# A vision-transformer kernel on eight cores: one wide matmul for each maximum, an earlier first image, a new instruction order

## The diff under test

The two key stacks of an item become one tile, so that a unit's maxima come from one matmul of 396 columns instead of two of 198. The convolution's weights are loaded by two transfers instead of six and are issued ahead of the second half of the first image; the first image comes in two halves, each with a semaphore of its own. The two biases that are spread over 99 partitions move from ScalarE's queue to the sync queue, behind the third image. The order of the steps is changed on all engines, all through the kernel; the first part of it is shown.

```diff
-    C.kst = [[sb(f"kst{q}{j}", [128, PAIRS, NTP], F32R) for j in range(2)] for q in range(STACKS)]
+    C.kst = [sb(f"kst{q}", [128, 2, PAIRS, NTP], F32R) for q in range(STACKS)]
...
-    def load_convolution():
-        sp.wait_ge(set_up, W_ZERO)
-        cw = A["L0_tok_conv_w"].rearrange("(c r x) d -> c r x d", c=3, x=PT)
-        for half in range(2):
-            for c in range(3):
-                sp.dma_start(w[RIGHT * half + c:RIGHT * half + RW:3, :, :], cw[c, :, HP * half:HP * half + HP, :])\
-                  .then_inc(conv_in, 16)
+    def load_convolution(half):
+        if half == 0:
+            sp.wait_ge(set_up, W_ZERO)
+        cw = A["L0_tok_conv_w"].rearrange("(c r x) d -> r c x d", c=3, x=PT)
+        sp.dma_start(w[RIGHT * half:RIGHT * half + RW, :, :], cw[:, :, HP * half:HP * half + HP, :]).then_inc(conv_in, 16)
...
+        load_rows(n, 0, GRID, loaded[n])
+
+    def load_rows(n, low, high, landed):
         for c in range(3):
...
+            sp.dma_start(img[n % BUFS][c:RW:3, low:high, :],
+                         A["x"][n, c, :, :].rearrange("(g r) w -> r g w", r=PT)[:, low:high, :]).then_inc(landed, 16)
+
+    def load_first_image(half):
+        load_rows(0, 7 * half, 7 * half + 7, rest_loaded if half else loaded[0])
...
     def right_halves(n):
-        act.wait_ge(loaded[n], 48)
...
         for c in range(2):
+            act.wait_ge(rest_loaded if n == 0 and c == 1 else loaded[n], 48)
...
         if n == 0 and c == 0:
-            pe.wait_ge(conv_in, 96)
+            pe.wait_ge(conv_in, 32)
...
-def load_row_biases(act, C, A):
+def load_row_biases(sp, C, A):
...
-        for j in range(2):
-            mm = pe.matmul(max_bank[u % 2][0:CP, j * NTP:(j + 1) * NTP],
-                           qst[q4][0:GUARD, g, c_ * CP:(c_ + 1) * CP], kst[q4][j][0:GUARD, g, :],
-                           start=True, stop=True)
-        mm.then_inc(max_sum, 1)
+        pe.matmul(max_bank[u % 2][0:CP, 0:2 * NTP], qst[q4][0:GUARD, g, c_ * CP:(c_ + 1) * CP], kst[q4][0:GUARD, :, g, :],
+                  start=True, stop=True).then_inc(max_sum, 1)
...
             def _(sp):
                 load_first_qkv(sp, C, A)
-                M.load_image(0)
-                M.load_convolution()
-                for u in range(1, 4):
-                    M.load_image(u)
+                M.load_convolution(1)
+                sp.wait_ge(M.gap_zero, 1)
+                M.load_first_image(0)
+                M.load_convolution(0)
+                M.load_first_image(1)
+                M.load_image(1)
+                M.load_image(2)
+                load_row_biases(sp, C, A)
+                M.load_image(3)
...
             def _(pe):
+                M.embed(0, 0)
+                M.turn_small()
+                M.embed(0, 1)
                 M.spread_tokens()
-                M.turn_small()
-                M.embed(0, 0)
-                M.embed(0, 1)
-                M.tree_round(0)
                 M.embed(1, 0)
                 L.turn_first(0)
+                M.tree_round(0)
                 L.project_in(0)
+                M.embed(1, 1)
                 M.tree_round(1)
-                M.embed(1, 1)
+                M.embed(2, 0)
                 M.tree_round(2)
-                M.embed(2, 0)
                 M.embed(2, 1)
```

More of the change, by code:

```diff
@@ L1599, in _ @@
                 L.store_guard(15)
-                for u in range(0, 4):
+                for u in range(0, 3):
                     X.spread_shares(u)
-                for u in range(0, 4):
+                X.store(0)
+                X.spread_shares(3)
+                for u in range(1, 4):
                     X.store(u)
@@ L1717, in _ @@
                 M.zero_gap(0)
+                M.zero_keys(0)
+                M.zero_gap(2)
+                M.position_and_cls()
                 M.walk_tokens()
-                M.zero_gap(2)
+                M.first_turned_weights()
+                M.add_position(0)
                 M.copy_small()
-                M.position_and_cls()
+                L.first_statistics(0)
+                L.first_norm(0)
                 M.tree_matrices()
[L1723 to L1726, removed]
+                M.zero_keys(1)
+                M.powers_of_p()
+                M.add_position(1)
                 M.copy_known(0)
-                L.first_norm(0)
-                M.powers_of_p()
-                M.zero_keys(1)
+                L.low_parts(0)
+                M.copy_known(1)
+                L.first_statistics(1)
                 M.zero_keys(2)
-                M.copy_known(1)
-                L.low_parts(0)
-                M.add_position(1)
+                L.first_norm(1)
                 M.copy_known(2)
-                L.first_statistics(1)
-                L.first_norm(1)
+                M.add_position(2)
                 L.maximum(0, 0)
                 L.maximum(0, 1)
-                M.add_position(2)
-                for u in range(2, 5):
+                M.copy_known(3)
+                for u in range(2, 6):
                     L.maximum(0, u)
-                M.copy_known(3)
-                L.maximum(0, 5)
                 L.values_with_bias(0)
                 L.maximum(0, 6)
+                M.copy_known(4)
                 L.maximum(0, 7)
@@ L1776, in _ @@
                 L.first_norm(4)
+                L.maximum(3, 0)
                 L.softmax_divided(1)
-                L.maximum(3, 0)
+                L.maximum(3, 1)
                 L.attention_residual(1)
-                L.maximum(3, 1)
                 L.maximum(3, 2)
+                L.maximum(3, 3)
                 L.second_norm(1)
-                L.maximum(3, 3)
+                L.maximum(3, 4)
                 L.low_parts(4)
-                for u in range(4, 8):
+                for u in range(5, 8):
                     L.maximum(3, u)
@@ L1820, in _ @@
                 L.first_norm(7)
+                L.maximum(6, 0)
                 L.softmax_divided(4)
-                L.maximum(6, 0)
+                L.maximum(6, 1)
                 L.attention_residual(4)
-                L.maximum(6, 1)
                 L.maximum(6, 2)
+                L.maximum(6, 3)
                 L.second_norm(4)
-                L.maximum(6, 3)
+                L.maximum(6, 4)
                 L.low_parts(7)
-                for u in range(4, 7):
-                    L.maximum(6, u)
+                L.maximum(6, 5)
                 L.values_with_bias(6)
+                L.maximum(6, 6)
+                M.text_rows()
                 L.maximum(6, 7)
@@ L1837, in _ @@
                 L.softmax_divided(5)
+                L.maximum(7, 1)
                 L.attention_residual(5)
-                L.maximum(7, 1)
                 L.maximum(7, 2)
+                L.maximum(7, 3)
                 L.second_norm(5)
+                L.maximum(7, 4)
                 L.low_parts(8)
-                for u in range(3, 7):
-                    L.maximum(7, u)
+                L.maximum(7, 5)
+                L.maximum(7, 6)
                 L.values_with_bias(7)
@@ L1855, in _ @@
                 L.second_norm(6)
-                L.maximum(8, 3)
                 L.low_parts(9)
-                L.maximum(8, 4)
-                L.maximum(8, 5)
+                for u in range(3, 7):
+                    L.maximum(8, u)
                 L.values_with_bias(8)
-                L.maximum(8, 6)
                 L.maximum(8, 7)
@@ L1866, in _ @@
                 L.maximum(9, 0)
+                L.softmax_divided(7)
                 L.maximum(9, 1)
-                L.softmax_divided(7)
                 L.maximum(9, 2)
-                L.maximum(9, 3)
                 L.attention_residual(7)
-                L.maximum(9, 4)
-                L.maximum(9, 5)
+                for u in range(3, 6):
+                    L.maximum(9, u)
+                L.second_norm(7)
+                L.maximum(9, 6)
                 L.values_with_bias(9)
-                L.maximum(9, 6)
                 L.maximum(9, 7)
-                L.second_norm(7)
                 L.low_parts(10)
@@ L1880, in _ @@
                 L.first_statistics(11)
+                L.maximum(10, 0)
                 L.softmax_divided(8)
-                L.maximum(10, 0)
                 L.first_norm(11)
@@ L1887, in _ @@
                 L.second_norm(8)
+                L.maximum(10, 3)
                 L.low_parts(11)
-                for u in range(3, 8):
+                L.values_with_bias(10)
+                for u in range(4, 8):
                     L.maximum(10, u)
-                L.values_with_bias(10)
                 L.mlp_residual(8)
@@ L1902, in _ @@
                 L.low_parts(12)
-                for u in range(4, 7):
-                    L.maximum(11, u)
+                L.maximum(11, 4)
+                L.maximum(11, 5)
                 L.values_with_bias(11)
+                L.maximum(11, 6)
                 L.maximum(11, 7)
@@ L1908, in _ @@
                 L.first_statistics(13)
+                L.softmax_divided(10)
```

(60 more changed lines are left out.)

811 lines of the change are left out of this document (401 added, 410 removed).

## The program it belongs to

```python
patches = patches_of(x)                        # 32 images, 14 x 14 patches of 3 * 16 * 16
h = concat([cls, patches @ conv_w + conv_b]) + pos_embed       # [32, 197, 128]
for i in range(4):
    y = layernorm(h, ln1_w[i], ln1_b[i])
    q, k, v = heads(y @ qkv_w[i] + qkv_b[i])   # 8 heads of 16
    attn = softmax(einsum('bhnd,bhmd->bhnm', q, k) * scale, axis=-1)
    h = h + (heads_together(attn @ v) @ proj_w[i] + proj_b[i])
    y = gelu(layernorm(h, ln2_w[i], ln2_b[i]) @ fc1_w[i] + fc1_b[i])
    h = h + (y @ fc2_w[i] + fc2_b[i])
h = layernorm(h, norm_w, norm_b)
h = concat([h, tree_positions(x_txt, p)], axis=1)              # 197 + 77 rows
h = h + joint_attention_and_mlp(layernorm(h))
h = h + mixture_of_8_experts_top_2(layernorm(h))
```

## Where the time went without the edit

| | |
|---|---|
| time, median of 3 runs | 378.69 us (374.81 to 379.85) |
| profiled execution, its own time | 377.07 us |
| span of the slowest core in it | 375.3 us |
| TensorE matmul (PE) busy | 326.5 us, 87% |
| VectorE (DVE) busy | 273.9 us, 73% |
| ScalarE (ACT) busy | 209.9 us, 56% |
| GpSimd (POOL) busy | 108.3 us, 29% |

### One profiled run, no edit

The page is one execution under the profiler, slowest core; times in us unless marked ns, Lnnn a source line. Parts: engine busy times, 40 slices in busy tenths (PEclk is TensorE's granted clock), DMA queues, the critical chain, the costliest instruction groups (busy, mean ns, idle before and its releaser), DMA issues.

```text
span 375.3 us, 8335 instructions; the slowest of 8 cores (364.6 to 375.3 us)
## 1 busy us (share of the span) xinstructions
PE 326.5 (87%) x3007; PEld 272.2 (73%) x3007; DVE 273.9 (73%) x937; ACT 209.9 (56%) x431; POOL 108.3 (29%) x199
## 2 busy tenths in 40 slices
PE   0599999989997898797798798998898999999995
PEld 0589875867786577676677576786676799898994
DVE  8635655867775687557678767968867789999993
ACT  2126152777794788777578577686734234524341
POOL 8100002421322123033253523474763502010000
PEclk9999896899998999899899999999999999999998
DMA  4962822432253331111121112000000303031400
GB/s 92 185 93 73 229 69 69 145 93 76 71 152 86 104 79 37 41 46 42 49 67 39 35 61 68 1 3 2 1 2 1 122 1 121 2 121 23 130 16 17
DMA packets 31427, 25.00 MB, mean 67 GB/s; under 512 B 6154, under 2 KB 30067, under 8 KB 30873
## 3 DMA queue, kind: packets, MB, share of 16 engines
q1 hardware_dynamic: 30390, 23.88, 23.5%
q10 hardware_dynamic: 995, 0.58, 0.6%
HBM read 14.01 MB, written 0.60 MB: 39 GB/s over the span
## 4 chain that ended last, share of the span: by engine, by line
PE 35%; DVE 16%; SPq 13%; issue 13%; DMA 9%; ACT 7%; POOL 6%; DVEq 0%; POOLq 0%; ACTq 0%
SPq L522 7%; DMA kst<-att_parts 7%; PE bank L1456 5%; PE bank L1465 5%; SPq L515 4%; PE bank L781 4%; PE bank L346 3%; PE bank L1216 3%; PE bank L800 2%; PE bank L821 2%; PE bank L768 2%; DVE att_negm L589 2%; DMA emb_w<-in_L_tok_conv_w_dram 2%; DVE att_xm L665 2%; PE bank L840 2%
## 5 line engine op out<-in xcount | busy, mean ns | idle before, releaser
L589 DVE TENSOR_REDUCE att_negm<-bank 99x2 f32<-99x394 f32 x128 | 69.1, 561 | 25.4 <-PE bank L781 24.3
L695 ACT ACTIVATE att_E<-bank 99x396 f32<-99x396 f32 (+1 forms) x128 | 58.8, 499 | 23.8 <-PE bank L768 22.0
L781 PE MATMUL bank<-kst,qst 112*99 112x198 f32 x256 | 52.6, 302 | 12.3 <-DMA kst<-att_parts 10.5
L781 PEld LDWEIGHTS bank<-kst,qst 112*99 112x99 f32 x256 | 36.4, 181 | 21.8 <-DMA kst<-att_parts 13.3
L768 PE MATMUL bank<-qst,kst 114*99 114x198 f32 (+1 forms) x256 | 47.3, 286 | 0.6 <-ACT att_E L695 0.4
L768 PEld LDWEIGHTS bank<-qst,kst 114*99 114x99 f32 (+1 forms) x256 | 33.9, 176 | 4.8 <-ACT att_E L695 2.6
L546 POOL TENSOR_TENSOR att_ve<-att_mv,eps 99x2 f32<-99x2 f32 x16 | 3.2, 197 | 97.2 <-DVE att_mv L603 97.2
L800 PE MATMUL bank<-att_E,vblk 98*32 98x198 f32 (+1 forms) x512 | 28.8, 342 | 1.7 <-ACT att_E L695 1.5
L800 PE MATMUL bank<-att_E,oblk 98*32 98x198 f32 (+1 forms) x512 | 28.5, 340 | 0.0
L346 PE MATMUL bank<-emb_w,emb_img 112*98 112x128 f32 x128 | 23.6, 345 | 3.7 <-DMA emb_w<-in_L_tok_conv_w_dram 3.5
L346 PEld LDWEIGHTS bank<-emb_w,emb_img 112*98 112x98 f32 x128 | 22.7, 263 | 4.0 <-DMA emb_w<-in_L_tok_conv_w_dram 3.5
(11 more groups left out here) (218 smaller groups left out, 814.7 us busy)
## 6 DMA issues: line engine op xcount, KB each, us to landing
qst<-att_parts SPq DMA_DIRECT2D x48, 99.0 KB, 2.6
kst<-att_parts SPq DMA_DIRECT2D x96, 49.5 KB, 2.3
tail_spread<-weights_dram SPq DMA_DIRECT2D x4, 1096.0 KB, 5.6
emb_img<-in_x_dram SPq DMA_DIRECT2D x12, 196.0 KB, 5.8
tail_ew<-in_L_ffn_w_dram SPq DMA_DIRECT2D x1, 1024.0 KB
tail_ew<-in_L_ffn_w_dram SPq DMA_DIRECT2D x2, 512.0 KB
layers_w_qkv<-in_L_tok_qkv_w_dram SPq DMA_DIRECT2D x1, 576.0 KB
layers_fc<-in_L_tok_fc_w_dram SPq DMA_DIRECT2D x1, 512.0 KB
```

Source lines behind the costliest of these rows:

```text
L589: dve.tensor_reduce(negm[p][:, c_, g::PAIRS], src, AX.X, ALU.max, negate=True).then_inc(maxed, 1)
L695: act.activation(E[c_][0:nk, g, :, :], score_bank[u % 2][0:nk, 0:2 * NTP].rearrange("p (j t) -> p j t", j=2), ACT.Exp, scale=HD ** -0.5).t ...
L781: mm = pe.matmul(max_bank[u % 2][0:CP, j * NTP:(j + 1) * NTP], qst[q4][0:GUARD, g, c_ * CP:(c_ + 1) * CP], kst[q4][j][0:GUARD, g, :], star ...
```

## Timing with the edit

New time over old: 0.9657, so faster.

| | before | after |
|---|---|---|
| time, median of 10 runs | 377.8 us | 364.3 us |
| span of the slowest core in the profiled execution | 375.3 us | 362.9 us |
| TensorE matmul (PE) busy | 326.5 us, 87% | 323.1 us, 89% |
| VectorE (DVE) busy | 273.9 us | 265.6 us |
| ScalarE (ACT) busy | 209.9 us | 210.7 us |

The ratio is 0.9657 (95% interval 0.961 to 0.9703): the change makes the kernel 3.4% faster, about 13 us. In some executions, whatever the kernel, the cores of one die show a lower granted clock and the time is some per cent longer (one here, of 387.2 us); ratios and averages leave these out.

A forecast was written before the change was run, and what follows sets the result against it. The prediction took TensorE's instruction stream to bound the kernel (matmuls busy 173.44 of 195 us between 60 and 255 us). Its sum was 378.7 - 6 - 3.5 - 0.5 = 368.7, say 369 us, between 362 and 377.

The forecast's parts named there:

- the merge: Maxima on TensorE: one matmul per unit loads weights once; 128 units save 10 us, counted as 6 us after losses.
- the earlier start: Kernel start: spread biases and half an image leave the first embedding's way, 4 us at 177 GB/s; 3.5 us kept.
- the new order: All engines: moved steps counted as a gain of 0.5 us, with large doubt.
- 0.08 us a unit: Maxima on TensorE: saving per unit, from a pair's 0.25 us against 0.165 us for 396 columns.
- don't shrink: TensorE's 10.5 us of waits for the stacking DMAs were claimed to stay, losing part of the 10 us saved.
- The merged matmul's slot: Maxima on TensorE: 396 columns at 2.4 GHz were taken as 0.165 us.
- out of the way: Kernel start, full DMA engines: about 0.4 MB of biases and 0.3 MB of image no longer delay the first embedding, 4 us.
- The rival in the prediction: TensorE's freed slots become longer stack and maxima waits, and a misfitted order outweighs the start: 381 us; no separate chance given.
- Its second half: All engines: an order fitted to other durations than the chip's costs more than the start gives; part of the 381 us.

## Looking back

### Why the prediction was right, and where its sum was wrong

The prediction said 369 us (362 to 377) and faster by over 2% at 0.60. The kernel takes 364.3 us against 377.8, so the direction and the range hold. The terms of the sum were 6 us for the merge, 3.5 us for the earlier start and 0.5 us for the new order. Measured, the merge is worth about 5 us alone and 1 to 2 us on top of the new order, the new loads nothing in the old order (the old loads under the new order were not tried), and the order 9 us. That 369 us came as near as it did is luck in part: two terms that were too large in the finished kernel made up for part of one that was far too small.

**The main cause is the new order of the steps.** With the merge and the new loads kept and the old order put back on all engines, the kernel took 373.1 us (ratio 0.9911 to the kernel before on the same chip), against 364.3 us (0.9657). With the old order up to the first two items and the new one from there on it took 365.1 us (0.9672), and with the new order only from the joint attention on 369.9 us (0.9836). So about 3 us come from the tail, 5 to 6 us from the layers, and none that can be resolved from the start. The prediction counted 0.5 us for the order "with large doubt"; this is the term that failed. It gave no working for it. The profile it had would have supported more: TensorE idled for 21.6 of the 195 us in the layers, in waits for key stacks, normalised rows and exponentials, and waits are what an order can move.

**What the order does there.** On average over the eight cores the items 5 to 8 take 48.5 us in the new order and 52.0 us in the old one with the same loads and the same merge, and the tail takes 102.2 instead of 105.1 us. On a core at a granted clock of 1.00 in both, against the kernel with the merge alone, TensorE is busy for 44.7 and 44.6 us in the items 5 to 8, but idle for 3.8 us instead of 6.0. Over the whole kernel it is not the key stacks that are waited for less (5.3 us in the new order, 5.8 in the old: less in the items 5 to 8, more in the items 9 to 12), but the rows that VectorE normalises (5.3 us, 9.3 in the old). Which swapped steps do this was not isolated, for the order acts as a whole: with the new order on TensorE, VectorE and ScalarE and the old one on the sync engine and GpSimd the kernel took 382.3 us, slower than before (378.5), and with the mirror image 377.4 us, slower than with the old order on all five (ratios 0.9973 and 0.9911). In the first, ScalarE stood for 5.51 us on the experts' weights, which its new order wants one item earlier than the old order of the transfers brings them.

**The merge (6 us forecast).** Alone it brings the kernel before from 377.2 to 372.1 us (ratio 0.9831). Undone in the kernel after, it costs 1.4 us by the medians and 2.3 by the ratios (365.7 against 364.3; ratios 0.9717 and 0.9657, with intervals that overlap). One weight load less a unit and 128 matmuls instead of 256 did come, but the forecast's way to its 6 us did not hold: 0.08 us a unit, less what waits for the stacks that "don't shrink" would swallow. Where no wait comes between, the next matmul starts 0.275 us after a pair begins and 0.265 us after a merged one in the old order, and 0.268 and 0.260 us in the new one: 0.01 us a unit, about 1 us in all. The merged matmul's slot, put at the 0.165 us of its columns, was mis-sized, for 0.18 us are reached only behind another score matmul, and behind the products with the values it is 0.26 us. The waits, for their part, did shrink: from 8.7 to 5.6 us for the key stacks on average over the eight cores with the merge alone. In the new order they are 5.2 us without the merge and 5.3 us with it, so there the merge has nothing left to shorten; that fits with its being worth less there. Why the merge shortens them was not tried.

**The earlier start (3.5 us forecast).** The first embedding starts at 10.8 us instead of 17.4 (the slowest cores; 9.9 to 12.3 and 15.2 to 17.5 us over all eight), more than was forecast, but VectorE's first maximum starts at 41.8 us instead of 38.0 on average over the cores. Two things take the lead back:

- The first image is in h at 19.3 us instead of 23.8, but its statistics also need the class rows, a transfer of 2 KB. It is issued at 13.0 us on ScalarE's queue and lands only at 23.9 us, behind the images and the two spread biases that the change has put on the sync engine's queue. Before, the same statistics started at 24.3 us with no wait. The forecast took the biases "out of the way" and did not ask in whose way they now were. With the biases issued behind the fourth image the statistics started at 20.7 us on that core, the first maximum at 38.6 us on average, and the kernel took 362.0 us (ratio 0.9623 against 0.9657, intervals that overlap). The Trainium skill, "DMA: Bandwidth & Descriptors", section "Issuing engines are not separate DMA queues", says that transfers issued by different engines run on the same 16 DMA engines and interleave. The trace agrees that they share them: the DMA share is 1.15 between 10 and 20 us, and the small transfer on the other queue took 10.8 us.
- The embedding's matmuls are slower. 16 of them take 3.6 to 3.7 us for each of the first six half images on core 0, and for at least the first two on every core. In the kernel before only the first sixteen did, and the later ones took 2.8 to 3.2 us. Why was not tried.

**What else moves the median.** The time is that of the slowest of eight cores. On average a core took 370.5 us before and 359.6 us after, and the mean granted clock went from 0.975 to 0.983 of the 2.4 GHz level. On the cores with a granted clock of 0.985 or more it was 366.4 and 358.8 us. So some 7.6 of the 10.9 us are there at a full clock, and the other 3 go with fewer stretches below it. The kernel with the old order and the rest new stands at 367.0 us, and at 362.9 us on its cores with a clock of 0.985 or more. So of the order's 7.4 us a core 4.1 are there at a full clock, about as much as the 3.5 us of the merge and the loads together, and the other 3 go with the clock (mean 0.974 in the old order, 0.983 in the new). No run here separates what lowers it.

The rival in the prediction, that freed slots turn whole into waits and the new order fits other durations than the chip's, with 381 us, did not come. Its second half did show in pieces, in the two kernels that have the new order on some of the engines alone (382.3 and 377.4 us).

### What to carry to other kernels

When a diff reorders steps on all engines, count the reorder as a term of its own: take the idle time of the bounding engine in each stretch as what it can win, and don't set it to zero because each swap looks small. Compare kernels that differ in one thing when the price of one instruction is wanted: between the two full kernels the merge seemed to save 0.02 to 0.04 us a unit, between kernels that differ in it alone 0.01. The orders of the engines belong together: a step moved earlier on one engine needs its inputs' transfers moved earlier on the queue that issues them, and half of such a change can be worse than none. When a large transfer is moved out of one path, look for the small transfers that are issued at that time on any queue, and for who waits for them.

### What the runs showed of the hardware that was not expected

- A transfer of 2 KB took 10.8 us from issue to landing while 0.4 MB of biases and two images were in flight on the other queue. With the biases issued later the consumer's wait for it was 1.9 us on average over the eight cores instead of 3.9.
- Sixteen of the embedding's matmuls took 3.73 us when they were the first work after 10.8 idle us and 3.6 to 3.7 us in the next five groups, and 2.9 us from 49 us on, while the granted clock in the records reads 1.00 (the 2.4 GHz level) in both stretches of core 0. On core 7, where the first two groups are as slow and the next two took 3.28 and 3.42 us, the records show 0.74 between 20 and 40 us. So the mean granted clock alone did not tell which matmuls were slow here; their own lengths did.
- The next matmul starts 0.19 us after one of 396 columns when that stands behind another score matmul, 0.26 us after it when it stands behind the products with the values, and 0.32 us when it stands behind a matmul with 128 columns of weights (medians of the kernel after, 90 to 241 us). Its own weight load of 99 columns takes 0.16 us. The Trainium skill, "TensorE: Matmul & The Clock Gate", section "LDWEIGHTS (loading the stationary operand)", gives P / 1.2 ns for P columns, 83 ns here; for these float32r weights the measurement is twice that, and the measurement decides.
